# Expert stages of a two-layer transformer block: the gates are turned later and spread in the third step

**Trace summary.** How to read it: one execution, slowest core, us unless ns; L and a number is a source line. 1 busy time by engine, 2 the same in 40 slices (tenths; PEclk the granted TensorE clock), 3 DMA queues, 4 the chain that set the end, 5 groups by cost and what they waited for, 6 DMA issues and landing times.

```text
span 686.3 us, 11929 instructions
## 1 busy us (share of the span) xinstructions
PE 584.1 (85%) x4295; PEld 443.6 (65%) x4295; DVE 519.9 (76%) x881; ACT 400.0 (58%) x660; POOL 348.3 (51%) x274
## 2 busy tenths in 40 slices
PE   5659999999999689999962667878756899999997
PEld 3436777778887557777741444555535678888885
DVE  5987999777877675777787197898885877777776
ACT  2606555665777456777733587675732556666663
POOL 0758667777888342233102078798891623333300
PEclk9978999999999679999986556575655799999999
DMA  9901000000000600000611510000100000000001
GB/s 328 305 9 32 1 0 1 1 0 1 1 0 1 245 1 0 1 1 0 194 52 12 36 39 25 27 26 25 37 13 5 0 1 0 1 1 0 1 1 31
DMA packets 37346, 25.07 MB, mean 37 GB/s; under 512 B 21428, under 2 KB 29792, under 8 KB 36772
## 3 DMA queue, kind: packets, MB, share of 16 engines
q1 hardware_dynamic: 37140, 23.54, 12.4%
q10 hardware_dynamic: 144, 0.72, 0.3%
HBM read 22.86 MB, written 1.40 MB: 35 GB/s over the span
## 4 chain that ended last, share of the span: by engine, by line
PE 73%; DVE 13%; ACT 7%; issue 3%; DMA 2%; POOL 1%; SPq 0%; DVEq 0%; ACTq 0%; POOLq 0%
PE ps L1410 17%; PE ps L1411 17%; PE ps L1412 17%; DVE mx L900 4%; PE ps L1708 3%; PE ps L1738 3%; PE ps L1438 2%; PE ps L1685 2%; ACT hat L763 2%; ACT attT L794 2%; PE ps L1749 2%; PE ps L1502 1%; PE ps L1393 1%; PE ps L1584 1%; PE ps L1585 1%
## 5 line engine op out<-in xcount | busy, mean ns | idle before, releaser
L526 POOL TENSOR_TENSOR pTl<-pT,pTh 128x512 fp32r<-128x512 f32 (+1 forms) x102 | 130.2, 1292 | 38.0 <-ACT pTh L670 35.3
L1081 DVE TENSOR_TENSOR hl<-ps,hh 128x512 fp32r<-128x512 f32 x128 | 86.2, 685 | 31.3 <-ACT hh L711 30.6
L669 ACT ACTIVATE pT<-ps 128x512 f32<-128x512 f32 (+1 forms) x102 | 61.2, 600 | 60.2 <-DVE ps L965 54.6
L464 POOL CAST wh<-w 128x512 fp32r<-128x512 f32 x32 | 19.3, 613 | 136.4 <-PE ps L1412 136.4
L1410 PE MATMUL ps<-lnTl,wh 128*128 128x512 f32 x192 | 77.9, 406 | 2.0 <-POOL wl L454 1.0
L1411 PE MATMUL ps<-lnTh,wl 128*128 128x512 f32 x192 | 77.2, 402 | 0.0
L1412 PE MATMUL ps<-lnTh,wh 128*128 128x512 f32 x192 | 77.1, 402 | 0.0
L827 ACT ACTIVATE sg<-ps,late 128x512 f32<-128x512 f32 x64 | 44.2, 690 | 49.0 <-PE ps L1412 48.9
L939 DVE TENSOR_TENSOR ps<-ps,pT 128x512 f32<-128x512 f32 x100 | 69.1, 691 | 2.7 <-ACT pT L669 0.7
L1377 DVE SCALAR_TENSOR_TENSOR ps<-ps,late,sg 128x512 f32<-128x512 f32 x64 | 48.3, 756 | 28.9 <-ACT sg L827 28.9
L711 ACT CAST hh<-ps 128x512 fp32r<-128x512 f32 x112 | 65.4, 584 | 4.9 <-DVE ps L1377 4.9
(11 more groups left out here) (213 smaller groups left out, 1358.0 us busy)
## 6 DMA issues: line engine op xcount, KB each, us to landing
w<-in_w SPq DMA_DIRECT2D x3, 2048.0 KB, 8.7
ctxT<-in_ctxT SPq DMA_DIRECT2D x3, 1024.0 KB, 10.2
vwin<-window_values SPq DMA_DIRECT2D x16, 192.0 KB, 2.9
late<-in_late SPq DMA_DIRECT2D x1, 1048.5 KB, 13.3
early<-in_early ACTq DMA_DIRECT2D x1, 705.5 KB, 6.5
xres<-in_x SPq DMA_DIRECT2D x1, 512.0 KB, 5.9
window_values<-vst SPq DMA_DIRECT2D x1, 512.0 KB
out_x<-xres SPq DMA_DIRECT2D x2, 256.0 KB, 2.4
```

Source lines behind the costliest of these rows:

```text
L526: pool.tensor_tensor(pTl[0:n, j % NPB, :], pT[0:n, j % NPB, :], pTh[0:n, j % NPB, :].bitcast(F32), ALU.subtract).then_inc(s_pl, 1)
L669: act.activation(pT[0:n, j % NPB, :], ps[0:n, score_bank(j), :], ACT.Exp).then_inc(s_p, 1)
L1081: dve.tensor_tensor(hl[:, n % 2, c, :], raw, hh[:, n % 2, c, :].bitcast(F32), ALU.subtract).then_inc(s_hl, 1)
```

**Starting point.**

| | before |
|---|---|
| time, median of 3 runs (lowest to highest) | 687.83 us (687.34 to 690.44) |
| the profiled execution's own time | 688.47 us |
| its span | 686.3 us |
| TensorE busy (share of the span) | 584.1 us (85%) |
| VectorE busy | 519.9 us (76%) |
| ScalarE busy | 400.0 us (58%) |
| GpSimd busy | 348.3 us (51%) |
| share of the chain that ended last: TensorE, VectorE, ScalarE | 73%, 13%, 7% |

**Computes.**

```python
# layer 0 (per expert e; keep drops tokens beyond the capacity)
h = gelu(einsum('ecd,edf->ecf', xg, w1) + b1[:, None, :])
y = einsum('ecf,efd->ecd', h, w2) + b2[:, None, :]
out = segment_sum((y * g[..., None]).reshape(-1, D), dispatch.reshape(-1), num_segments=T + 1)[:T]

# layer 1
for e in range(8):
    h = silu(xt @ W1[e] + b1[e]) * (xt @ W2[e] + b2[e])
    y = y + (h @ W3[e] + b3[e]) * cw[:, e:e + 1]
```

**Modification.** In both stages the gates are turned at the end of the second step instead of the first, into one bank: the first half's tokens in partitions 0 to 7, the second half's in 32 to 39. ScalarE and VectorE split each half on its own, so the constant that picks an expert's row and the bias matrix carry their rows twice. The first step's down-projection stands after this turning, at the end of the second step, and no longer after the first spreading of gates. The first two spreadings and the two bias products go to other banks, in the third step; the second step's down-projection stands in one piece at the end of the third, and the third spreading after it. From the fourth step on the order is as before.

```diff
+        TURNED_GATES = 7
+        SPREAD_FIRST = [[6, 5], [7, 7]]
+        BIAS_BANK = [[7, 6], [7, 7]]
...
+        def spread_bank(layer, n):
+            return SPREAD_FIRST[layer][n] if n < NH else GATE_BANK[layer] + n % 2
...
-                pool.tensor_copy(expert_row[:], ea("ident")[:, 0:E].unsqueeze(2).to_broadcast([P, E, P])).then_inc(s_row, 1)
+                one, other = (ea("ident")[:, at:at + E].unsqueeze(2).to_broadcast([P, E, P]) for at in (0, 32))
+                pool.tensor_tensor(expert_row[:], one, other, ALU.add).then_inc(s_row, 1)
...
# ScalarE, per layer
-                act.copy(gTh[0:E, :].rearrange("p (b n) -> p b n", b=NH), ps[0:E, bank:bank + 2, :]).then_inc(s_gTh, 1)
+                for h in range(NH):
+                    act.copy(gTh[32 * h:32 * h + E, h * HALF:(h + 1) * HALF], ps[32 * h:32 * h + E, TURNED_GATES, :]).then_inc(s_gTh, 1)
...
-                if n == 1 and c == 2:
+                if (n, c) == (1, FC - 1):
+                    gate_rows(0)
+                if (n, c) == (2, 0):
                     spread_gates(0, 0)
+                if (n, c) == (2, 1):
                     first_sum(0, 0)
-                if n == 1 and c == 3:
+                if (n, c) == (2, 2):
                     first_sum(0, 1)
-                if c == FC - 1 and n == 0:
-                    gate_rows(0)
-                if c == FC - 1 and n >= 1:
+                if (n, c) == (2, 3):
+                    spread_gates(0, 1)
+                if (n, c) == (3, 0):
+                    spread_gates(0, 2)
+                if c == FC - 1 and n >= 3:
                     spread_gates(0, n)
...
# VectorE: split_hidden and combine
+                if (n, c) == (1, FC - 1):
+                    split_gates(layer)
...
-                if n == 0 and c == FC - 1:
-                    split_gates(layer)
...
-                if n >= 2 and c == 0:
+                if (n, c) == (2, FC - 1):
+                    weigh(layer, 0)
+                    add_up(layer, 0)
+                if n >= 3 and c == 0:
                     weigh(layer, n - 2)
                     add_up(layer, n - 2)
...
# TensorE: down, first chunk of a step
-                    pe.wait_ge(s_gBs, layer * STEPS + n + 1)
+                    if n == 0:
+                        pe.wait_ge(s_m12, layer + 1)
+                    else:
+                        pe.wait_ge(s_gBs, layer * STEPS + n + 1)
...
# TensorE: experts
-                        if (n, c) == (0, FC - 1):
+                        if (n, c) == (1, FC - 1):
                             gates(layer)
-                        if (n, c) == (1, 2):
+                        if (n, c) == (2, 0):
                             spread_gates(layer, 0)
+                        if (n, c) == (2, 1):
                             last_biases(layer, 0)
-                        if (n, c) == (1, 3):
+                        if (n, c) == (2, 2):
                             last_biases(layer, 1)
-                        if 2 <= n < STEPS and c == FC - 1:
+                        if (n, c) == (2, 3):
+                            spread_gates(layer, 1)
+                        if 3 <= n < STEPS and c == FC - 1:
                             spread_gates(layer, n)
-                        if n >= 2:
+                        if n >= 3:
                             down(layer, n - 1, c)
-                    if n == 1:
+                    if n in (1, 2):
                         for c in range(FC):
-                            down(layer, 0, c)
-                        spread_gates(layer, 1)
+                            down(layer, n - 1, c)
+                    if n == 2:
+                        spread_gates(layer, 2)
```

More of the change, by code:

```diff
@@ L685, in gate_rows @@
             def gate_rows(layer):
-                bank = GATE_BANK[layer]
                 act.wait_ge(s_gT, layer + 1)
                 act.wait_ge(s_gz, layer + 1)
-                act.copy(gTh[0:E, :].rearrange("p (b n) -> p b n", b=NH), ps[0:E, bank:bank + 2, :]).then_inc(s_gTh, 1)
+                for h in range(NH):
+                    act.copy(gTh[32 * h:32 * h + E, h * HALF:(h + 1) * HALF], ps[32 * h:32 * h + E, TURNED_GATES, :]).then_inc(s_gTh, 1)
             def first_sum(layer, h):
                 act.wait_ge(s_b2, layer * NH + h + 1)
-                act.copy(accT[:, h * HALF:(h + 1) * HALF], ps[:, GATE_BANK[layer] + 1, :]).then_inc(s_b2s, 1)
+                act.copy(accT[:, h * HALF:(h + 1) * HALF], ps[:, BIAS_BANK[layer][h], :]).then_inc(s_b2s, 1)
             def spread_gates(layer, n):
                 act.wait_ge(s_gB, layer * STEPS + n + 1)
-                act.copy(gB[:, n % 2, :], ps[:, GATE_BANK[layer] + n % 2, :]).then_inc(s_gBs, 1)
+                act.copy(gB[:, n % 2, :], ps[:, spread_bank(layer, n), :]).then_inc(s_gBs, 1)
             def high_hidden(layer, k):
@@ L834, in _ @@
                     break
-                if n == 1 and c == 2:
+                if (n, c) == (1, FC - 1):
+                    gate_rows(1)
+                if (n, c) == (2, 0):
                     spread_gates(1, 0)
+                if (n, c) == (2, 1):
                     first_sum(1, 0)
-                if n == 1 and c == 3:
+                if (n, c) == (2, 2):
                     first_sum(1, 1)
-                if c == FC - 1 and n == 0:
-                    gate_rows(1)
-                if c == FC - 1 and n >= 1:
+                if (n, c) == (2, 3):
+                    spread_gates(1, 1)
+                if (n, c) == (3, 0):
+                    spread_gates(1, 2)
+                if c == FC - 1 and n >= 3:
                     spread_gates(1, n)
@@ L1030, in split_gates @@
             def split_gates(layer):
[L1032 to L1035, removed]
+                for h in range(NH):
+                    hs = slice(h * HALF, (h + 1) * HALF)
+                    dve.wait_ge(s_gTh, layer * NH + h + 1)
+                    at = slice(32 * h, 32 * h + E)
+                    dve.tensor_tensor(gTl[at, hs], ps[at, TURNED_GATES, :], gTh[at, hs].bitcast(F32), ALU.subtract).then_inc(s_gTl, 1)
             def weigh(layer, n):
@@ L1554, in gates @@
             def gates(n):
-                bank = GATE_BANK[n]
                 pe.wait_ge(s_gate, n + 1)
                 for i in range(TT):
-                    last = pe.transpose(ps[0:E, bank + i // 4, (i % 4) * P:(i % 4 + 1) * P], gate[:, i, :], ea("ident"))
+                    at = 32 * (i // 4)
+                    last = pe.matmul(ps[at:at + E, TURNED_GATES, (i % 4) * P:(i % 4 + 1) * P], gate[:, i, :], ea("ident"),
+                                     start=True, stop=True)
                 last.then_inc(s_gT, 1)
@@ L1565, in last_biases @@
                     pe.wait_ge(s_b2l, layer + 1)
-                else:
-                    pe.wait_ge(s_b2s, layer * NH + h)
+                if BIAS_BANK[layer][h] == spread_bank(layer, 0):
+                    pe.wait_ge(s_gBs, layer * STEPS + 1)
+                if h == 1 and BIAS_BANK[layer][0] == BIAS_BANK[layer][1]:
+                    pe.wait_ge(s_b2s, layer * NH + 1)
                 hs = slice(h * HALF, (h + 1) * HALF)
-                three(ps[:, GATE_BANK[layer] + 1, :], b2h[:], b2l[:], gTh[:, hs], gTl[:, hs], True, True).then_inc(s_b2, 1)
+                three(ps[:, BIAS_BANK[layer][h], :], b2h[:], b2l[:], gTh[:, hs], gTl[:, hs], True, True).then_inc(s_b2, 1)
             def spread_gates(layer, n):
@@ L1576, in spread_gates @@
                     pe.wait_ge(s_row, layer + 1)
-                    pe.wait_ge(s_gTl, layer + 1)
-                if n == 1:
+                    pe.wait_ge(s_gTl, (layer + 1) * NH)
+                if n == 1 and spread_bank(layer, 1) == BIAS_BANK[layer][1]:
                     pe.wait_ge(s_b2s, (layer + 1) * NH)
@@ L1582, in spread_gates @@
                     pe.wait_ge(s_acc, layer * STEPS + n - 1)
-                dst, hs = ps[:, GATE_BANK[layer] + n % 2, :], slice(h * HALF, (h + 1) * HALF)
+                dst, hs = ps[:, spread_bank(layer, n), :], slice(h * HALF, (h + 1) * HALF)
                 pe.matmul(dst, expert_row[:, e, :], gTl[:, hs], start=True, stop=False)
@@ L1805, in _pad_rows @@
     z[:a.shape[0]] = a
+    z[32:32 + a.shape[0]] = a
     return z
```

**Outcome.** Slower: a run takes 2.0% more time than it did.

| | before | after |
|---|---|---|
| time, median (lowest to highest) | 687.78 us (687.34 to 690.44) | 702.38 us (701.71 to 703.86) |
| ratio to before, 95% interval | | 1.020 (1.0175 to 1.0226) |
| the profiled execution's own time, its span | 688.47 us, 686.3 us | 702.59 us, 700.8 us |
| first expert stage | 116.86 us | 124.52 us |
| TensorE idle in it; slow matmuls | 5.5 us; 18 | 10.8 us; 32 |

The change made the kernel slower by 14.6 us, about 2%. A stage is counted here from the first matmul of its routing logits to the first matmul that turns its sum back, as the timeline gives them (before: 235.11 to 351.97 and 530.04 to 680.41; after: 234.79 to 359.31 and 536.41 to 694.86).

A forecast was written before the change was run, and what follows sets the result against it. TensorE was taken to bound the two expert stages; its added idle and turning time less removed waits gave 3.4 plus 4.8, together 8.2 us on 687.8, so 696.0 us, with 690.0 to 701.5 holding it 8 times in 10.

The forecast's parts named there:

- Slower, because the copies of the gates lie on the path: Both stages: new TensorE waits for ScalarE's copies, 1.65 and 2.1 us in the first, 1.1 and 1.5 us in the second.
- The removed waits are worth about 1.3 us in each stage: TensorE waits removed: first stage 0.71 us and two shorter ones, about 1.3 us; second stage 0.92 and about 0.4 us.
- The amount of TensorE work stays, but it moves: Both stages: unchanged work, but the gates' turning, formerly in waiting time, now stands between busy matmuls, about 1 us each.
- the sum of 8.2 us: Both stages' net added time: 3.4 us in the first and 4.8 us in the second, on 687.8 us.
- After the turning, the second step starts when VectorE has split the first halves: First stage, kernel before: after the turning, the next up-projection starts when the first halves are split; no size given.
- The strongest way to the other side: ScalarE and VectorE, freed of second-step gate work, run ahead; new waits vanish, time near 686 us; chance of faster 0.07.

**Why the prediction was wrong on the size.**

The main cause of the 14.6 us is new waiting of TensorE in the third step and at the start of the fourth in both expert stages, five waits of together 8.4 us: the copies of the second and third spread gates are each asked for by a down-projection that stands right behind the spreading or one up-projection after it, and in the second stage the gates' low halves are queued on VectorE behind a product of the third step. With all these waits but one of 0.88 us taken away by reordering alone, and with GpSimd's addition turned back into a copy, the kernel took 690.23 us, 1.0022 times the kernel before instead of 1.020 times.

- *Slower, because the copies of the gates lie on the path.* Right, and each wait sized within 0.3 us. Forecast were waits of 1.65 and 2.1 us in the first stage, 1.1 and 1.5 us in the second and 2.5 us for the low halves; the profile shows 1.94, 1.95, 0.88, 1.34 and 2.30 us, together 8.4 us against 8.85 us. Listing the spreadings earlier shortened the first stage by 4.5 us, and splitting the gates earlier shortened the second by 2.6 us, each against an execution with as many matmuls at the lower clock. The waits of 0.88 and 1.34 us were not undone by themselves.
- *The removed waits are worth about 1.3 us in each stage.* Right as far as it went: the wait of 0.71 us at the first spreading of the first stage is gone; in the second stage the one of 0.92 us became the one of 2.30 us above, about as forecast. The shorter waits in this term were not measured by themselves.
- *"The amount of TensorE work stays, but it moves."* This step failed, in two ways, and with it the sum of 8.2 us and the range that ended at 701.5 us. First, the time of the same matmuls did not stay: in the profile 52 matmuls of the two stages ran at the lower clock (1.2 instead of 2.4 GHz) instead of 30, and 22 times 0.20 us (a start every 0.43 instead of every 0.23 us) is 4.4 us. The forecast had no term for it, although the trace before already showed slow matmuls behind idle time at 249 us. Second, turning the gates with a plain matmul into shifted rows takes 16 instructions and 1.42 us, not about 1 us: some 0.8 us over both stages.
- *After the turning, the second step starts when VectorE has split the first halves.* This step put at nothing a later arrival of the gates before that split, and it failed by about 2 us over both stages. It is right for the first stage that the split decides the start, but the diff also makes GpSimd add two broadcasts instead of copying one, 1.89 us instead of 1.04 us, and VectorE's gate computation stands still beside it. Alone in the kernel before, the addition lengthened the stages by 1.10 and 0.87 us (689.92 us against 689.36 us, ratio 1.002 with an interval from 1.0002 to 1.0038). With the change the second step started 0.85 and 0.89 us later than before; in the kernel of 690.23 us, with a copy again, it started as before.
- The terms add up within the profile: 8.2 us forecast, 4.4 us of clock, 0.8 us of turning and 2.0 us of GpSimd are 15.4 us; the stages grew by 15.7 us. That they meet so closely is in part luck, as the forecast waits were 0.4 us too long and the clock's term differs between executions.
- *The strongest way to the other side*, that VectorE and ScalarE run far enough ahead for the waits to vanish, did not happen: ScalarE can't copy gates before TensorE has spread them, however far ahead it is.

The term of the clock is not a constant of the change. In one execution with the first stage just as the change leaves it, that stage had 23 matmuls at the lower clock instead of 32, none of them behind its two new waits, and was 1.85 us shorter; in another, with the second stage as the change leaves it, that stage had 13 instead of 20. And with matmuls put into three of the idle times the clock stayed up there, but fell behind another wait, and the kernel took 701.06 us, no measurable gain. How much of the 14.6 us is clock is therefore known for the profiled execution alone, and what makes it fall stays open: the kernel without the waits was back at 18 and 13 slow matmuls (18 and 12 before the change), which fits the waits as the reason, but stages that kept them came down to 23 and 13 as well.

**What to carry to other kernels.**

When a producer and its consumer are moved together on the bounding engine, the round trip through the other engine (matmul, copy, matmul) comes to light; count the work that the list keeps between the two, and list the producer earlier by the length of the round trip. Look at the queue that a small helper lands in: the split of the gates cost 2.6 us only because it stood behind a product that was not ready. Cost the unremarkable lines of a diff as well: a two-input GpSimd instruction outside the bounding engine's work reached the end through VectorE.

**What the runs showed of the hardware that was not expected.**

- A VectorE instruction of 128x64 elements took 1.81 us instead of 0.23 us beside a GpSimd addition of 1.89 us, and ended 0.09 us after it. Beside the shorter copy of the kernel before, 1.04 us, the corresponding one took 0.94 us. The Trainium skill's page "SBUF — State Buffer", section "SBUF: two separate sides", states that VectorE and GpSimd share a pair of ports as an exclusive lock, that a VectorE operation with two SBUF inputs meets it only against a GpSimd operation that reads SBUF, and that whichever comes second blocks fully; the trace agrees for this pair, which is of that kind, with the numbers above.
- TensorE's clock fell from 2.4 to 1.2 GHz behind idle times of 1.94 and 1.95 us in one execution and stayed at 2.4 GHz behind the same two waits, 1.94 us each, in another; a wait of 2.30 us was followed by slow matmuls in one kernel and by none in another. The Trainium skill's page "TensorE: Matmul & The Clock Gate", section "What's actually happening", states that the gate goes by how busy TensorE was recently and, of the warm-up at a kernel's start, that the number of slow matmuls differs from run to run of one kernel; the traces show the same in the middle of a kernel, with 32 and 23 of them in the same stage.
